# Graph attention on one core: output products eight slots behind the scores, and a written-out order for the last work

## The diff under test

The output product of a graph is done eight slots behind its scores instead of four, and its store ten instead of six; the turned context gets six places instead of two. The slot function stops after slot 125, the one with the last projections. What is left (scores 126 and 127, P times V for 124 to 127, output products 118 to 127 and all that belongs to them) is written out in one list for each engine. In these lists the last context is split by ScalarE and VectorE instead of GpSimd, the turned P of graph 127 is issued ahead of the context of graph 125, and the last two graphs are stored singly. No arithmetic is added or left out.

The new functions `score`, `project_out`, `mix_values`, `mask_scores`, `row_max`, `low_half`, `normalise`, `add_residual`, `exponentials`, `high_half` and `split_context` hold the code that stood in the slots, with graph numbers as arguments; with the exception of the waits shown below they issue the same instructions.

```diff
@@ -35,8 +35,9 @@
 SPLIT_BEHIND = 1
 MIX_BEHIND = 2
 TURN_BEHIND = 3
-OUT_BEHIND = 4
-STORE_BEHIND = 6
+OUT_BEHIND = 8
+STORE_BEHIND = 10
+C_RING = 6
 RING = 16
 V_RING = 8
 
...
@@ -109,7 +110,7 @@
-        c_turned = sb("c_turned", [P, 2, 2, C, S], F16)
+        c_turned = sb("c_turned", [P, C_RING, 2, C, S], F16)
         y_out = sb("y_out", [P, 2, 2, H], F32)
...
@@ -169,7 +170,9 @@
         s_context = sem("s_context")
         s_c_hi = sem("s_c_hi")
         s_c_lo = sem("s_c_lo")
-        s_c_turned = [sem(f"s_c_turned{i}") for i in range(2)]
+        s_last_c_hi = sem("s_last_c_hi")
+        s_last_c_lo = sem("s_last_c_lo")
+        s_c_turned = [sem(f"s_c_turned{i}") for i in range(C_RING)]
         s_y = sem("s_y")
         s_out = sem("s_out")
 
@@ -186,7 +189,8 @@
 
         FIRST = -STATS_AHEAD
         EARLY = 4
-        LAST = B - 2 + STORE_BEHIND
+        LAST = B - 1 - PROJ_AHEAD
+        LATE = LAST - OUT_BEHIND + 1
 
         def first_slots(slot, start, end):
             for g in range(start, end):
@@ -205,6 +209,11 @@
 
         def proj_bank(g, use):
             return ps_proj[(5 * g + use) % 3]
+
+        def out_bank(y):
+            if y < LATE:
+                return proj_bank(y + OUT_BEHIND, OUT_USE)
+            return proj_bank(LAST, OUT_USE + 1 + y - LATE)
 
         def split_matmuls(o, pairs, start, stop):
             for i, (w, m) in enumerate(pairs):
@@ -230,6 +239,31 @@
             load_w(2, Wv)
             for n in range(2):
                 load_adj(n, n)
+
+            def turn_c(t):
+                if t == B - 1:
+                    sp.wait_ge(s_last_c_lo, 1)
+                else:
+                    done(sp, s_c_lo, t)
+                done(sp, s_y, t - C_RING)
+                sp.dma_start_transpose(c_turned[:, t % C_RING, :, :, :].rearrange("p l c k -> p (l c) k"),
+                                       c_half[:, t % 2, :, :].rearrange("p l n -> p (l n)")).then_inc(
+                                           s_c_turned[t % C_RING], 16)
+
+            def turn_p(p):
+                done(sp, s_p_lo, p)
+                done(sp, s_pv, p - 2)
+                sp.dma_start_transpose(p_turned[:, p % 2, :, :, :].rearrange("p l h k -> p (l h) k"),
+                                       p_half[:, p % 2, :, :].rearrange("p l n -> p (l n)")).then_inc(
+                                           s_p_turned[p % 2], 16)
+
+            def store(n):
+                done(sp, s_out, 2 * n + 1)
+                sp.dma_start(out_pair[n], y_out[:, n % 2, :, :]).then_inc(s_store[n % 2], 16)
+
+            def store_one(y):
+                done(sp, s_out, y)
+                sp.dma_start(out[y], y_out[:, (y // 2) % 2, y % 2, :]).then_inc(s_store[(y // 2) % 2], 16)
 
             def slot(g, s):
                 n = g // 2
@@ -243,21 +277,14 @@
                         h_half[:, at(s, HT_AHEAD), :, :].rearrange("p l n -> p (l n)")).then_inc(
                             s_h_turned[at(s, HT_AHEAD)], 16)
                 if s % 2 == 0 and has(g - STORE_BEHIND):
-                    parity, _ = pair_of(s, -STORE_BEHIND)
-                    done(sp, s_out, g - STORE_BEHIND + 1)
-                    sp.dma_start(out_pair[n - STORE_BEHIND // 2], y_out[:, parity, :, :]).then_inc(s_store[parity], 16)
+                    store(n - STORE_BEHIND // 2)
                 if s % 2 == 0 and has(g) and has(g + 4):
                     parity, _ = pair_of(s, 0)
                     done(sp, s_mask, g + 1)
                     load_adj(n + 2, parity)
                 t = g - TURN_BEHIND
                 if has(t):
-                    ring = (s - TURN_BEHIND) % 2
-                    done(sp, s_c_lo, t)
-                    done(sp, s_y, t - 2)
-                    sp.dma_start_transpose(c_turned[:, ring, :, :, :].rearrange("p l c k -> p (l c) k"),
-                                           c_half[:, ring, :, :].rearrange("p l n -> p (l n)")).then_inc(
-                                               s_c_turned[ring], 16)
+                    turn_c(t)
                 if s % 2 == 0 and has(g + 4) and has(g + 8):
                     parity, _ = pair_of(s, 0)
                     done(sp, s_h, g + NORM_AHEAD)
@@ -266,17 +293,28 @@
                     load_x(n + 4, parity)
                 p = g - SPLIT_BEHIND
                 if has(p):
-                    ring = (s - SPLIT_BEHIND) % 2
-                    done(sp, s_p_lo, p)
-                    done(sp, s_pv, p - 2)
-                    sp.dma_start_transpose(p_turned[:, ring, :, :, :].rearrange("p l h k -> p (l h) k"),
-                                           p_half[:, ring, :, :].rearrange("p l n -> p (l n)")).then_inc(
-                                               s_p_turned[ring], 16)
+                    turn_p(p)
 
             run_slots(slot, FIRST)
 
-            for parity in range(2):
-                sp.wait_ge(s_store[parity], 16 * (B // 4))
+            store((LATE - 1) // 2)
+            turn_c(B - 5)
+            turn_p(B - 3)
+            turn_c(B - 4)
+            turn_p(B - 2)
+            store((LATE + 1) // 2)
+            turn_p(B - 1)
+            turn_c(B - 3)
+            store((LATE + 3) // 2)
+            store((LATE + 5) // 2)
+            turn_c(B - 2)
+            turn_c(B - 1)
+            store((LATE + 7) // 2)
+            store_one(B - 2)
+            store_one(B - 1)
+
+            sp.wait_ge(s_store[0], 16 * (B // 4))
+            sp.wait_ge(s_store[1], 16 * (B // 4 + 1))
 
         @block.gpsimd
         def _(pool):
...
@@ -290,6 +328,14 @@
                                     base=0, pattern=[[-1, P]], channel_multiplier=1).then_inc(s_ident, 1)
             nc.gpsimd.memset(v_hi[:, :, :, D:V1], 1.0).then_inc(s_ones, 1)
 
+            def split_context(t):
+                done(pool, s_context, t)
+                landed(pool, s_c_turned[(t - 2) % C_RING], (t - 2) // C_RING)
+                nc.gpsimd.tensor_copy(c_half[:, t % 2, 0, :], context[:, t % 2, :]).then_inc(s_c_hi, 1)
+                done(pool, s_c_hi, t)
+                nc.gpsimd.tensor_tensor(c_half[:, t % 2, 1, :], context[:, t % 2, :], c_half[:, t % 2, 0, :],
+                                        ALU.subtract).then_inc(s_c_lo, 1)
+
             def slot(g, s):
                 if g == FIRST + EARLY:
                     pool.wait_ge(s_out_bias, 1)
...
@@ -346,6 +387,9 @@
             pool.wait_ge(s_peak, 6)
             nc.gpsimd.partition_all_reduce(peak_vf_all[:, :], peak_vf[:, :], P, RMAX).then_inc(s_peak_all, 1)
             run_slots(slot, FIRST + EARLY)
+
+            for t in range(B - 5, B - 1):
+                split_context(t)
 
         @block.scalar
         def _(act):
...
@@ -420,6 +468,15 @@
             first_slots(slot, FIRST + EARLY, FIRST + EARLY + 1)
             matrix_hi(3)
             run_slots(slot, FIRST + EARLY + 1)
+
+            high_half(B - 3)
+            for g in range(B - 2, B):
+                exponentials(g)
+                high_half(g)
+            done(act, s_context, B - 1)
+            landed(act, s_c_turned[(B - 3) % C_RING], (B - 3) // C_RING)
+            nc.scalar.activation(c_half[:, (B - 1) % 2, 0, :], context[:, (B - 1) % 2, :],
+                                 ACT.Copy).then_inc(s_last_c_hi, 1)
 
         @block.vector
         def _(dve):
...
@@ -561,9 +632,72 @@
             rest(3)
             run_slots(slot, FIRST + EARLY + 1)
 
+            mask_scores(B - 2)
+            row_max(B - 2)
+            low_half(B - 3)
+            add_residual(LATE)
+            normalise(B - 4)
+            mask_scores(B - 1)
+            row_max(B - 1)
+            low_half(B - 2)
+            add_residual(LATE + 1)
+            normalise(B - 3)
+            low_half(B - 1)
+            for y in range(LATE + 2, LATE + 5):
+                add_residual(y)
+            normalise(B - 2)
+            add_residual(LATE + 5)
+            normalise(B - 1)
+            dve.wait_ge(s_last_c_hi, 1)
+            ring = (B - 1) % 2
+            nc.vector.tensor_tensor(c_half[:, ring, 1, :], context[:, ring, :], c_half[:, ring, 0, :],
+                                    ALU.subtract).then_inc(s_last_c_lo, 1)
+            for y in range(LATE + 6, B):
+                add_residual(y)
+
         @block.tensor
         def _(pe):
...
@@ -623,35 +746,11 @@
                     weights_ready(2)
                     split_matmuls(proj_bank(g, V_USE)[:, 0:H], pairs, True, True).then_inc(s_v, 1)
                 if has(y):
-                    ring = (s - OUT_BEHIND) % 2
-                    landed(pe, s_c_turned[ring], y // 2)
-                    if has(k):
-                        done(pe, s_chunk_lo[1], k)
-                    else:
-                        done(pe, s_v_lo, B - 1)
-                        done(pe, s_out, y - 3)
-                    pairs = []
-                    for c in range(C):
-                        pairs += [(c_turned[:, ring, 0, c, :], w_hi[:, 3, c, :]),
```

(41 more changed lines are left out.)

## The program it belongs to

```python
h = maximum(layernorm(x), 0)
q, k, v = h @ Wq + bq, h @ Wk + bk, h @ Wv + bv      # 6 heads of 64
scores = q @ k.T / sqrt(64) + where(adj, 0, -9e15)   # per graph and head
ctx = softmax(scores) @ v
out = x + ctx @ Wf + bf
```

## Baseline

| | before |
|---|---|
| median of 3 runs | 985.23 us (985.2 to 985.9) |
| the profiled execution, its own time | 984.17 us |
| its span, first to last instruction | 982.3 us |
| mean granted clock of TensorE, of full speed | 0.980 |
| TensorE busy | 929.8 us (95%) |
| VectorE busy | 840.8 us (86%) |
| ScalarE busy | 629.0 us (64%) |
| GpSimd busy | 645.4 us (66%) |
| DMA queue of the core's data | 84.0% of 16 engines' span |

### Its profile

How to read it: one execution, slowest core, us unless ns; L and a number is a source line. 1 busy time by engine, 2 the same in 40 slices (tenths; PEclk the granted TensorE clock), 3 DMA queues, 4 the chain that set the end, 5 groups by cost and what they waited for, 6 DMA issues and landing times.

```text
span 982.3 us, 27870 instructions
## 1 busy us (share of the span) xinstructions
PE 929.8 (95%) x10374; PEld 692.6 (71%) x10374; DVE 840.8 (86%) x1816; ACT 629.0 (64%) x1546; POOL 645.4 (66%) x1036
## 2 busy tenths in 40 slices
PE   1579999999999999999999999999999999999985
PEld 0357777777777777777777777777777777777763
DVE  3459999999898998989898998989898998989883
ACT  2357676666667676666667676666667676666661
POOL 2467767677676767677676767677676767677621
PEclk9699999999999999999999999999999999999997
DMA  6048988998999889898999989998998889888865
GB/s 163 16 73 159 180 172 153 173 179 170 162 175 176 167 160 176 163 175 166 184 157 170 179 170 163 164 185 163 163 176 176 167 160 176 175 162 166 158 117 125
DMA packets 460358, 157.48 MB, mean 160 GB/s; under 512 B 425872, under 2 KB 460176, under 8 KB 460224
## 3 DMA queue, kind: packets, MB, share of 16 engines
q1 hardware_dynamic: 458528, 154.33, 84.0%
q10 hardware_dynamic: 1600, 1.18, 0.4%
q0 software_dynamic: 96, 0.20, 0.1%
HBM read 29.82 MB, written 25.17 MB: 56 GB/s over the span
## 4 chain that ended last, share of the span: by engine, by line
PE 91%; DVE 1%; DMA 1%; POOL 1%; ACT 1%; issue 0%; SPq 0%; POOLq 0%; DVEq 0%; ACTq 0%
PE ps_proj L211 76%; PE ps_scores L604 8%; PE ps_ctx L648 2%; PE ps_ctx L650 2%; PE ps_ctx L652 2%; DMA c_turned<-c_half 1%; POOL resid L298 1%; DMA p_turned<-p_half 0%; ACT ps_scores L404 0%; DVE qk_lo L441 0%; DVE w_lo L428 0%; ACT h_rows L379 0%; DVE y_out L501 0%; POOL c_half L307 0%; DVE masked L466 0%
## 5 line engine op out<-in xcount | busy, mean ns | idle before, releaser
L211 PE MATMUL ps_proj<-h_turned,w_hi 128*128 128x256 f16 x2304 | 396.1, 275 | 13.2 <-DVE w_lo L428 11.3
L211 PE MATMUL ps_proj<-h_turned,w_lo 128*128 128x256 f16 x1152 | 315.6, 274 | 0.0
L370 ACT ACTIVATE qk_hi<-ps_proj,b_up 128x256 f16<-128x256 f32 x384 | 179.9, 470 | 164.5 <-PE ps_proj L211 164.4
L211 PEld LDWEIGHTS ps_proj<-h_turned,w_hi 128*128 128x128 f16 x2304 | 207.7, 98 | 50.3 <-issue 15.3
L441 DVE SCALAR_TENSOR_TENSOR qk_lo<-ps_proj,b_up,qk_hi 128x256 f16<-128x256 f32 x384 | 183.1, 477 | 64.0 <-ACT qk_hi L370 64.0
L404 ACT ACTIVATE ps_scores<-masked,neg_max 128x128 f32<-128x128 f32 x768 | 232.4, 358 | 3.2 <-DVE neg_max L472 3.0
L305 POOL CAST c_half<-context 128x384 f16<-128x384 f32 x128 | 64.6, 504 | 238.0 <-DVE context L509 238.0
L211 PE MATMUL ps_proj<-w_hi,h_turned 128*128 128x384 f16 x768 | 189.4, 329 | 10.7 <-DVE qk_lo L441 5.5
L211 PE MATMUL ps_proj<-w_hi,c_turned 128*128 128x384 f16 x768 | 190.2, 330 | 8.4 <-DMA c_turned<-c_half 8.4
L397 ACT ACTIVATE v_hi<-ps_proj 128x384 f16<-128x384 f32 x128 | 63.2, 494 | 131.4 <-PE ps_proj L211 131.4
L338 POOL TENSOR_TENSOR resid<-x_in,out_bias 128x384 f32<-128x384 f32 x124 | 123.7, 997 | 9.9
(11 more groups left out here) (61 smaller groups left out, 1616.3 us busy)
## 6 DMA issues: line engine op xcount, KB each, us to landing
x_in<-in_x_dram SPq DMA_DIRECT2D x64, 384.0 KB, 3.9
out_dram<-y_out SPq DMA_DIRECT2D x64, 384.0 KB, 3.0
adj_in<-in_adj_dram SPq DMA_DIRECT2D x64, 32.0 KB, 2.6
h_turned<-h_half SPq DMA_TRANSPOSE x128, 4.0
p_turned<-p_half SPq DMA_TRANSPOSE x128, 4.6
c_turned<-c_half SPq DMA_TRANSPOSE x128, 2.9
w_raw<-in_L_gnn_Wq_dram SPq DMA_DIRECT2D x1, 576.0 KB, 9.6
w_raw<-in_L_gnn_Wk_dram ACTq DMA_DIRECT2D x1, 576.0 KB, 11.1
```

What stands on the lines that cost most here:

```text
L211: last = nc.tensor.matmul(o, w, m, start=start and i == 0, stop=stop and i == len(pairs) - 1)
L370: nc.scalar.activation(qk_hi[:, parity, a, c, :], proj_bank(g, c)[:, 0:PAIR], ACT.Identity, bias=b_up[:, a, c:c + 1]).then_inc(s_chunk_hi[ ...
```

## Measured

| | before | after |
|---|---|---|
| median (6 runs each) | 985.42 us | 979.71 us |
| profiled execution, its own time | 984.17 us | 979.45 us |
| its span | 982.3 us | 977.7 us |
| mean granted clock | 0.980 | 0.993 |
| TensorE busy | 929.8 us | 926.3 us |

A forecast was written before the change was run, and what follows sets the result against it. The prediction took TensorE to bound the kernel between the start and the last projections. From 985.2 us it subtracted 4.7 for the start and 3.5 for the ending, giving 977.0 us, range 973.5 to 981.0.

The forecast's parts named there:

- the middle gains nothing: Between the start and the last projections: moving output products gains nothing, since their number stays; a slot of 81 matmuls takes 7.13 us.
- The start: Slots 4 to 7 lose their output product, 0.94 to 1.50 us each; the last projection ends 4.7 us earlier.
- the rival that the DMA queue sets the early slots: Early slots: VectorE or the nearly full DMA queue sets their time, not TensorE; about 988 us, slower given 0.03.
- a later end: Ending, same rival: ten products between last attention steps delay next P or residual additions some 2 us beyond old end; 0.03.
- The ending: After the last projections: last P turned earlier, about 3 us, plus 0.5 us for clock and shared context splitting; 3.5 us.
- the early turn of the last P: Ending: the last P, ready near 962, is turned before the context it stood behind; about 3 us earlier.
- the four products fit in the holes: Ending: four output products come back, 6 us of TensorE work, and fit where TensorE was busy 2.89 of 5 us.
- The clock: Ending: last product took 3.08 us at clock 0.50, 1.5 at full clock; 0.5 us counted with the last context's shared splitting.

## Review

### Why the prediction was right

The forecast was 977.0 us, in a range of 973.5 to 981.0; 979.71 us was measured, 5.7 us less than before. Direction and range held, and one term was much too large. The main cause of the measured gain is the written-out order of the last work, which shortened the ending from 35.8 to 31.6 us: 4.2 us, against 5.7 us between the medians. With the orders alone, products still four slots behind, the ending took 31.2 us and the kernel 981.2 us against 985.0. The other 1.5 us come from early slots that lost their output product, which is the delay's work: that stretch took 886.4 to 886.6 us in five traces with the delay and VectorE's work whole, and 888.0 and 888.3 us in the two without it. Within the orders no single part is shown to be the cause: with one part put back by itself the kernel was still 4.7 to 5.7 us faster than the kernel before measured beside it.

**That the middle gains nothing.** Right: in both kernels TensorE is busy for all of 500 to 800 us, and a slot takes 7.13 us.

**The start, forecast at 4.7 us.** The prediction had four slots give up 0.94 to 1.5 us each, so that the last projection ends 4.7 us earlier. This term was mis-sized; it measured 1.5 us (888.0 to 886.5 us from the first scores to those of graph 125), and in the profiled executions the last projections started only 0.4 us earlier. I had taken 6.19 us for a slot without output product, from matmuls counted in a window of 75 to 100 us, and gone on from there towards TensorE's limit of 6.0 us in all. That window was misread: output products run in it from 86.8 us on. The slots' own starts say 6.36 us, in the kernel before (slots 1 to 4) as in most of the changed one's. Four slots at 7.13 - 6.36 = 0.77 us could give 3.1 us. About half of that was lost again: one slot took 7.56 us, in which TensorE waited 1.9 us for a turned h, and another 6.6. So the rival that the DMA queue sets the early slots had a part; its other half, a later end, did not come. With 0.9 us of VectorE work a slot taken away these slots shrank by only 0.2 us and the long slot stayed, so VectorE's work alone did not hold them. What exactly delays that one turned h was not separated: the issue of the P turn ahead of it in SyncE's queue took 2.09 us, against 1.44 in the median of the trace, and the transfer itself 4.7, against 3.8.

**The ending, forecast at 3.5 us.** It gave 4.2 us, by three pieces: the last P times V ends 2.5 us earlier, the last output product ends 1.2 us sooner behind it, and the final store takes 0.5 us less. That the sum came out near the forecast is in part luck: the turn of the last P, which was to give some 3 us, was not what the end waited for, and half-speed products, counted in a term of 0.5 us, stood for 3.1 us of the old chain (both below).

**That the early turn of the last P is what the end gains from.** Mostly wrong as a cause. The turn is issued at 962.93 us instead of 965.46, which is 2.2 us earlier counted from the masking of graph 125:

```profile
962.93 1.46 SPq L256 DMA_TRANSPOSE p_turned<-p_half  x1
```

With it put back behind context 125 the last P times V ended 1.0 us later; but the ending grew by 0.4 us only and the median was 980.3 us, 4.7 us faster than the kernel before instead of 5.7. Behind the last P times V TensorE then waited 0.2 us for turned contexts instead of 1.0, so most of the delay vanished in a wait that was there anyway. This holds with ten products left for the ending; with six left the swap was not tried.

**That the four products fit in the holes.** Right: with them the ending took 31.6 us, without them, under the same orders, 31.2, for 5.8 us of work. They add nothing to the gain of the ending, and the order decides how well they fit. With the delay alone the kernel took 982.6 us: the ending was 1.0 us shorter than before in spite of four products more, but six products stood in a row behind the last P times V, 8.8 us. In the written-out order four do, 7.1 us. With only TensorE's order of products put back, the trace showed the 8.8 us again and an ending 1.9 us longer. But that trace is of the slowest of four executions (981.6 us, the others 979.8 to 980.4), and the median, 980.1 us, is 0.4 us above the full change's, with intervals that overlap. So the times do not show that this piece matters.

**The clock.** I counted 0.5 us for it and the split of the last context; the rows say more. TensorE's stretches of the ending before and after (us of PE, PEld, DVE, ACT, POOL, granted clock, DMA share, GB/s):

```profile
956.00:960.00 4.00, 1.93 (x8) 0.89 (x7) 3.27 (x4) 2.64 (x9) 1.42 (x2) 0.71 0.85 151
...
968.00:972.00 4.00, 3.84 (x30) 2.21 (x29) 1.37 (x3) 0.00 (x0) 0.58 (x2) 0.58 0.68 179
...
976.00:980.00 4.00, 2.73 (x9) 1.02 (x7) 0.62 (x1) 0.00 (x0) 0.00 (x0) 0.50 0.00 0
```

```profile
956.00:960.00 4.00, 2.71 (x17) 1.42 (x15) 3.43 (x5) 2.61 (x7) 1.42 (x2) 1.00 0.88 136
...
968.00:972.00 4.00, 2.96 (x20) 1.59 (x18) 2.07 (x4) 0.52 (x1) 0.00 (x0) 1.00 0.93 239
972.00:976.00 4.00, 2.60 (x16) 1.37 (x14) 1.24 (x2) 0.00 (x0) 0.00 (x0) 1.00 0.40 147
```

Before, TensorE waited 8.4 us in three pieces for turned contexts; the product of context 123 and the last product, both on the chain, then took 3.08 us each at clock 0.50 (1.2 GHz). After, its waits for turned contexts and turned P came to 3.7 us and a product took 1.55 us at 1.00 (2.4 GHz). Two products at half speed made the chain 3.1 us longer than at full speed, where the prediction counted 0.5 us for the clock and the last context's split together. The Trainium skill, page TensorE: Matmul & The Clock Gate, section "HAM oscillation", says that waits for DMA between bursts of matmuls let the clock fall, so that the next burst starts slow; the two traces above agree (0.50 behind waits of up to 3.3 us, 1.00 where none was above 1.8). The others do so only in part: with context 125 turned first TensorE waited up to 2.6 us and the clock stayed at 1.00, while with the delay alone no wait was above 2.2 us and it fell to 0.67. The clock can't be set by itself, so its share was not separated from that of the waits: with TensorE's products in slot order it fell to 0.62 within the ending, with the orders alone to 0.57. In the latter the product of context 123 still took 2.78 us on the chain, and yet the ending was 4.6 us shorter than before. So a full clock throughout is not needed for the short ending.

**The last context split by ScalarE and VectorE, and the single stores.** With both put back the kernel took 979.5 us, no slower. The pair's store costs 0.5 us at the end; the split lies off the chain, which in the changed kernel runs through context 126. That context was late in part for a store: VectorE's addition ahead of it waited 0.9 us until a store had landed, and the store had been issued behind a P turn.

**The parts don't add up in the ending.** By the traces the delay alone shortened it by 1.0 us, the orders alone by 4.6 and both together by 4.2. In the medians (2.5, 3.8 and 5.7 us) the intervals are too wide to tell a sum from less than a sum.

### What to carry to other kernels

Write the last work of a pipelined kernel out by itself, so that each engine takes the dependent steps in the order in which the end needs them; here that alone gave the short ending. Independent work of the limiting engine that has to be moved to the end costs little if it stands between the dependent steps: then count what still stands in a row behind the last one. Work left out of early slots gives back only down to the next loop's period: read that period from the starts of slots that already lack the work and not from a window in which other slots lie, and expect the transfers that feed the slots to take part of the gain. An earlier step is worth little if the next one waits for something else anyway, so undo the parts one by one before naming one of them the cause; if each costs little by itself, say that only the whole is shown.

### What the runs showed of the hardware

The issue of a turn took 1.4 us in the median for a P, 1.2 to 1.35 us for a context and 1.6 us for an h, but up to 2.8 us in single cases (kernels before and after, from 110 us on). A P landed 4.4 to 4.6 us after its issue in the median, an h 3.8 to 4.0 and a context 2.9. Executions of one kernel on one chip differed by up to 4 us (983.3 to 987.3 us for the kernel before, 17 executions), which is most of the whole effect. The instants at which slots start were steadier: from the first scores to graph 125 the five traces with the delay and VectorE's work whole differ by 0.2 us. No kernel has a second trace, so how far an ending varies from one execution to the next is not known, and differences of a few tenths of a us between endings are not shown.
